# Attention scores and maxima as float32r products on 32 and 34 rows, from one stack in three buffers

## The chip, the cores and the metric

The kernel runs on one core of a Trainium2 chip. The metric is the device time of one execution in microseconds (us); lower is better.

## What is computed

One transformer layer on x of shape (4, 1024, 128): attention with 16 heads of 8 channels and a rotary embedding, then a feed-forward stage in which each token goes to the best of eight experts. Cut to what matters here:

```python
def _L0_attn_ref(x, Wq, Wk, Wv, Wo):          # x is the layer-normed input
    ...
    q = q * cos - jnp.roll(q, 1, axis=-1) * sin
    k = k * cos - jnp.roll(k, 1, axis=-1) * sin
    ...
    scores = jnp.einsum('bhqd,bhkd->bhqk', q, k) / math.sqrt(hd)   # hd = 8
    attn = jax.nn.softmax(scores, axis=-1)
    ctx = jnp.einsum('bhqk,bhkd->bhqd', attn, v)
    ...
x = x + _L0_attn_ref(_layernorm(x, axis=-1), ...)
x = x + _L0_ffn_ref(_layernorm(x, axis=-1), ...)    # argmax over 8 experts, gelu FFN of 128 x 512
```

The choice of expert hangs on an argmax, so the scores are wanted at nearly float32 accuracy.

## The kernel before

Four stages follow each other, with a barrier of all engines between: the projection (`project_inputs`), attention (`attend`), `route`, and `expert_ffn`. Each engine has its own program, in the order in which the code is written; semaphores tie them together.

**Projection.** Over four batches: normalize, transpose, project q, k and v, apply the rotary factors on VectorE. Each of q and k is then split into three bf16 pieces (`qk_pieces`) whose sum is the float32 value: VectorE casts the first, POOL subtracts, ScalarE casts the second, POOL subtracts again. That is four POOL subtractions of 128x1024 and two ScalarE casts for each batch. SyncE stores the pieces to `q_parts` and `k_parts`, v to `v_ones`; after batch 1 it also issues the first 12 stack loads.

**Attention.** A head has only 8 channels, so the contraction of a score would use 8 rows. The pieces fill more: a *stack* holds every pairing of a piece of q with a piece of k on its own rows, and one product over these rows sums them all. The stack for the exact scores (`exp_q`, `exp_k`) has 9 pairings x 8 = 72 rows, and 3 rows more which add the negated row maximum ("shift") in three pieces: 75 rows. The stack for the maxima (`max_q`, `max_k`) has 56 rows (7 pairings), twice: from row 0 and from row 64.

There are 16 iterations (4 batches x 4 groups of G = 4 heads). An iteration has 16 steps t. In step t TensorE does, in this order:

- `probs_v`: for each of the four heads, probabilities times v into nine columns of `o_ps` (float32, two records each)
- four score products `score_tile` (128x512 each, into one of three banks `s_ps`), LEAD = 7 tiles ahead; a tile may start when the exponential of the tile three before it is done (`exp_done`)
- two maxima `max_pair` of the *next* iteration, each 128 queries by 1024 keys as two halves `kh` into one of two buffers `m_ps`; the halves use rows 0 and 64, so they lie on different rows of the array.

ScalarE does the four exponentials of a step (`probs`), VectorE the two reductions (`neg_max`). After 16 reductions VectorE transposes the maxima, POOL splits them into bf16 pieces (`split_shift`), and SyncE takes them through memory into the shift rows of the score stack (`store_shift`). The maxima of iteration 0 have no scores to lie beside and are done first, 32 of them. The last iteration has scores and no maxima. SyncE also loads the stacks: 18 transfers and one of v an iteration, into two buffers.

Of the kernel before, what the change touches and what calls it, by code (L numbers as in the profile page):

```python
# [7 lines left out]
F32 = mybir.dt.float32  # L8
U32 = mybir.dt.uint32
I32 = mybir.dt.int32  # L10
BF16 = mybir.dt.bfloat16
ALU = mybir.AluOpType
# [8 lines left out]
P = 128  # L21
# [24 lines left out]
def s_bank(par, n):  # L46

    return (n + par) % SBANKS


def s_last_user(i, par, n):

    if n >= SBANKS:
        return i * (STEPS * G) + (n - SBANKS + 1)
    last = max(m for m in range(STEPS * G) if s_bank(1 - par, m) == s_bank(par, n))
    return (i - 1) * (STEPS * G) + (last + 1)


def attention_ffn(nc, x, wq_t, wk_t, wv_t, wo_t, rope, ident, wr, br, w1, b1, w2, b2, tie, before, spare, plan, tokens, out):

    q_parts = nc.dram_tensor("q_parts", (PIECES, NIT, HD, G, S), BF16).ap()
    k_parts = nc.dram_tensor("k_parts", (PIECES, NIT, HD, G, S), BF16).ap()
    v_ones = nc.dram_tensor("v_ones", (NIT, P, TILES * G * VW), F32).ap()
    ctx_raw = nc.dram_tensor("ctx_raw", (2 * NIT, P, HALF), F32).ap()
    shift_rows = nc.dram_tensor("shift_rows", (2, PIECES, QUAD, P), BF16).ap()
# [3 lines left out]
    with ExitStack() as ctx:  # L69
# [15 lines left out]
        with ExitStack() as of_attention:  # L85
            def stack(name, n):
                return [of_attention.enter_context(nc.sbuf_tensor(f"{name}{p}", [P, n, S], BF16)) for p in range(2)]


            stacks = (stack("max_q", G), stack("max_k", G), stack("exp_q", G), stack("exp_k", G))  # L90
            v_sb = [of_attention.enter_context(nc.sbuf_tensor(f"v_sb{p}", [P, TILES, G, VW], F32)) for p in range(2)]

            max_in = [of_attention.enter_context(nc.semaphore(f"max_in{p}")) for p in range(2)]
            exp_in = [of_attention.enter_context(nc.semaphore(f"exp_in{p}")) for p in range(2)]

            leaving = [of_attention.enter_context(nc.sbuf_tensor(name, shape, dt)) for name, shape, dt in
                       (("qk_pieces", [P, PIECES, 2, S], BF16), ("v_stage", [P, NG, TILES, G * VW], F32))]
            parts_out = [of_attention.enter_context(nc.semaphore(name)) for name in ("q_parts_out", "k_parts_out")]
            v_out = of_attention.enter_context(nc.semaphore("v_out"))
            project_inputs(nc, x, wq_t, wk_t, wv_t, rope, ident, x_all, ident_sb, stacks, max_in[0], leaving,  # L100
                           parts_out, v_out, q_parts, k_parts, v_ones)
            attend(nc, *stacks, v_sb, max_in, exp_in, parts_out, v_out, q_parts, k_parts, v_ones, shift_rows, ctx_raw,
                   raw, raw_in, route_inputs, route_inputs_in)
# [12 lines left out]
PARTS = 16  # L116
MAX_LOAD = 16 * 12
EXP_LOAD = 16 * 6
VLOAD = 16


def load_max_stacks(sp, q_parts, k_parts, i, q_dst, k_dst, done):

    for half in range(2):
        row = 64 * half
        for a in range(2):
            load_piece(sp, q_parts, a, i, q_dst, row + a * PIECES * HD, PIECES, done)
            load_pieces(sp, k_parts, i, k_dst, row + a * PIECES * HD, done)
        load_piece(sp, q_parts, 2, i, q_dst, row + 2 * PIECES * HD, 1, done)
        load_piece(sp, k_parts, 0, i, k_dst, row + 2 * PIECES * HD, 1, done)  # L130


def load_exp_stacks(sp, q_parts, k_parts, i, q_dst, k_dst, done):

    for a in range(PIECES):
        load_piece(sp, q_parts, a, i, q_dst, a * PIECES * HD, PIECES, done)
        load_pieces(sp, k_parts, i, k_dst, a * PIECES * HD, done)


def load_piece(sp, parts, a, i, dst, row, times, done):  # L140

    src = parts[a, bass.ds(i, 1)].rearrange("o c j s -> c o (j s)").to_broadcast([HD, times, G * S])
    sp.dma_start(dst[row:row + times * HD].rearrange("p j s -> p (j s)"), src).then_inc(done, 16)


def load_pieces(sp, parts, i, dst, row, done):

    src = parts[:, bass.ds(i, 1)].rearrange("a o c j s -> (o c) a (j s)")
    sp.dma_start(dst[row:row + PIECES * HD].rearrange("p j s -> p (j s)"), src).then_inc(done, 16)
# [37 lines left out]
def project_inputs(nc, x, wq_t, wk_t, wv_t, rope, ident, x_all, ident_sb, stacks, max_in0, leaving, parts_out, v_out,  # L187
                   q_parts, k_parts, v_ones):

    with ExitStack() as ctx:  # L190
# [20 lines left out]
        qk_rest = sb("qk_rest", [P, 2, S])  # L211
        qk_pieces, v_stage = leaving
# [18 lines left out]
        piece0_done = sem("piece0_done")  # L231
        rest_done = sem("rest_done")
        piece1_done = sem("piece1_done")
        piece2_done = sem("piece2_done")
# [4 lines left out]
        def _(sp):  # L239
# [9 lines left out]
            def batch(b):  # L249

                for t, parts in enumerate((q_parts, k_parts)):
                    sp.wait_ge(piece0_done, 2 * b + t + 1)
                    sp.wait_ge(piece1_done, 2 * b + t + 1)
                    sp.wait_ge(piece2_done, 2 * b + t + 1)
                    sp.dma_start(parts[:, bass.ds(b * NG, NG)].rearrange("a g c j s -> (g c j) a s"),
                                 qk_pieces[:, :, t, :]).then_inc(parts_out[t], PARTS)
# [8 lines left out]
            max_q, max_k = stacks[0:2]  # L265
            for t in range(2):
                sp.wait_ge(parts_out[t], PARTS)
            load_max_stacks(sp, q_parts, k_parts, 0, max_q[0], max_k[0], max_in0)
# [4 lines left out]
        def _(pool):  # L273
# [3 lines left out]
            def batch(b):  # L277
                for t in range(2):

                    pool.wait_ge(piece0_done, 2 * b + t + 1)  # L280

                    pool.wait_ge(piece2_done, 2 * b)
                    nc.gpsimd.tensor_tensor(qk_rest[:, t, :], qk_rot[:, t, :], qk_pieces[:, 0, t, :],
                                            ALU.subtract).then_inc(rest_done, 1)
                for t in range(2):
                    pool.wait_ge(piece1_done, 2 * b + t + 1)
                    nc.gpsimd.tensor_tensor(qk_pieces[:, 2, t, :], qk_rest[:, t, :], qk_pieces[:, 1, t, :],
                                            ALU.subtract).then_inc(piece2_done, 1)
# [4 lines left out]
            for n, exp_k in enumerate(stacks[3]):  # L293
                nc.gpsimd.memset(exp_k[64:96, :, :], 1.0).then_inc(shift_ones, 1)
# [6 lines left out]
        def _(dve):  # L301
# [9 lines left out]
            def batch(b):  # L311
                for t, done in enumerate((q_done, k_done)):
                    dve.wait_ge(done, b + 1)

                    dve.wait_ge(rest_done, 2 * b)
# [4 lines left out]
                    nc.vector.tensor_copy(qk_pieces[:, 0, t, :], qk_rot[:, t, :]).then_inc(piece0_done, 1)  # L320
# [16 lines left out]
        def _(act):  # L337
# [5 lines left out]
            def batch(b, last=False):  # L343
# [12 lines left out]
                for t in range(2):  # L356
                    act.wait_ge(rest_done, 2 * b + t + 1)
                    nc.scalar.copy(qk_pieces[:, 1, t, :], qk_rest[:, t, :]).then_inc(piece1_done, 1)
# [36 lines left out]
def attend(nc, max_q, max_k, exp_q, exp_k, v_sb, max_in, exp_in, parts_out, v_out, q_parts, k_parts, v_ones, shift_rows,  # L395
# [7 lines left out]
    with ExitStack() as ctx:  # L403
# [14 lines left out]
        neg_rest = sb("neg_rest", [P, 2, QUAD])  # L418
        zero_row = sb("zero_row", [P, QUAD])
        neg_pieces = sb("neg_pieces", [P, 2, PIECES, QUAD], BF16)  # L420

# [9 lines left out]
        zero_set = sem("zero_set")  # L431
# [13 lines left out]
        SHIFT_LOAD = 16  # L445
        SHIFT_STORE = 16 * PIECES

        def store_shift(sp, m, hf, par):

            sp.wait_ge(neg_split, 2 * m + hf + 1)  # L450
            for a in range(PIECES):
# [3 lines left out]
            sp.dma_start(exp_q[par][PRODUCTS:SCORE_ROWS, :, hf * HALF:(hf + 1) * HALF],  # L455
                         shift_rows[hf, :, 0:16].rearrange("a (j c) q -> a j (c q)", j=G)).then_inc(shift_in[hf], 16)

        @block.sync
        def _(sp):
# [4 lines left out]
            load_exp_stacks(sp, q_parts, k_parts, 0, exp_q[0], exp_k[0], exp_in[0])  # L464
            sp.dma_start(v_sb[0][:].rearrange("p c j w -> p (c j w)"), v_ones[0]).then_inc(exp_in[0], VLOAD)
            load_max_stacks(sp, q_parts, k_parts, 1, max_q[1], max_k[1], max_in[1])
            store_shift(sp, 0, 0, 0)

            def iteration(i, par, last=False):
                store_shift(sp, i, 1, par)  # L470
                if not last:

                    sp.wait_ge(m_free, 2 * M_HALF * (i + 1))
                    load_max_stacks(sp, q_parts, k_parts, (i + 2) % NIT, max_q[par], max_k[par], max_in[par])

                    if not (isinstance(i, int) and i == 0):
                        sp.wait_ge(pv_done, STEPS * i)
                    load_exp_stacks(sp, q_parts, k_parts, i + 1, exp_q[1 - par], exp_k[1 - par], exp_in[1 - par])
                    sp.dma_start(v_sb[1 - par][:].rearrange("p c j w -> p (c j w)"),
# [842 lines left out]
```

## Time and profile before

| | |
|---|---|
| time, median of 3 runs | 1081.06 us (1080.55 to 1081.82) |
| the profiled execution: its own time | 1077.89 us |
| its span in the profile | 1075.3 us |
| TensorE (PE) busy | 88% |
| VectorE (DVE) busy | 74% |
| ScalarE (ACT) busy | 61% |
| POOL busy | 14% |
| HBM | 95 GB/s over the span |

A busy share is an average over the four stages; what counts for a change in attention is who waits for whom there. PEld is TensorE's weight load, which precedes each product and may lie beside an earlier one. A product's time in the profile runs from its issue to its modelled end, so products that follow each other overlap in it: their cost is the distance from one start to the next.

### The profile page before, as it was taken

To read this page: it belongs to the slowest core of one execution; us is meant where nothing else is said; L and a number is where in the kernel's file an instruction comes from. 1 tells how busy PE (TensorE), PEld (TensorE's weight loads), DVE (VectorE), ACT (ScalarE), POOL (GpSimd) and SP (SyncE) were. 2 spreads that over 40 slices of the span, in tenths; PEclk is the share of its full clock that TensorE was granted. 3 is DMA by queue.
4 is the path that set the end of the run, shared out by engine and by line. 5 is a ranking of instruction groups with operands and counts; after the bars stand their busy time and mean duration, and the time that the engine had idled before them with its cause. 6 is when DMAs were issued, how large, how long until landed. Compare 5 with 4: busy or idle time off the path is not lost. (4 is left out here: it accounts for less than half of the span.)

```text
span 1075.3 us, 20019 instructions
## 1 busy us (share of the span) xinstructions
PE 942.2 (88%) x5185; PEld 316.0 (29%) x5186; DVE 797.0 (74%) x1174; ACT 659.5 (61%) x1212; POOL 153.2 (14%) x274
## 2 busy tenths in 40 slices
PE   3635899999999999999999999999997577549996
PEld 2310122222222222222222222222212466426664
DVE  7829788888888888888888888888840456636664
ACT  2320588888888888888888888888886111023331
POOL 4540000000000000000000000000000133314443
PEclk9765799999999999999999999999999566569999
DMA  3554223141331413314133141331430943132221
GB/s 108 185 194 131 69 63 104 49 130 50 90 102 49 129 48 92 101 50 129 49 92 99 51 129 48 92 97 53 129 104 26 340 125 121 39 92 74 69 66 35
DMA packets 62172, 102.24 MB, mean 95 GB/s; under 512 B 19914, under 2 KB 40781, under 8 KB 55904
## 3 DMA queue, kind: packets, MB, share of 16 engines
q1 hardware_dynamic: 58752, 95.06, 31.0%
q0 software_dynamic: 2816, 6.32, 1.6%
q10 hardware_dynamic: 576, 0.53, 0.2%
q8 instruction: 13, 0.21, 0.1%
q14 instruction: 15, 0.12, 0.0%
HBM read 76.55 MB, written 25.84 MB: 95 GB/s over the span
## 5 line engine op out<-in xcount | busy, mean ns | idle before, releaser
L542 DVE TENSOR_REDUCE neg_max<-m_ps 128x1 f32<-128x1024 f32 x512 | 601.9, 1220 | 102.6 <-PE m_ps L604 101.1
L578 ACT ACTIVATE probs<-s_ps 128x512 f32<-128x512 f32 x1024 | 577.5, 599 | 158.5 <-PE s_ps L623 138.4
L623 PE MATMUL s_ps<-exp_q,exp_k 75*128 75x512 bf16 x1024 | 353.1, 389 | 3.6 <-ACT probs L578 3.6
L634 PE MATMUL o_ps<-probs,v_sb 128*9 128x512 f32 x2048 | 268.6, 596 | 0.9 <-ACT probs L578 0.7
L604 PE MATMUL m_ps<-max_k,max_q 56*128 56x512 bf16 x1024 | 206.8, 401 | 30.0 <-DVE neg_max L542 16.4
L623 PEld LDWEIGHTS s_ps<-exp_q,exp_k 75*128 75x128 bf16 x1024 | 78.2, 97 | 343.1 <-ACT probs L578 286.1
L517 POOL TENSOR_TENSOR neg_pieces<-neg_t,zero_row 128x32 bf16<-128x32 f32 x32 | 8.0, 250 | 676.5 <-DVE neg_t L548 676.5
L604 PEld LDWEIGHTS m_ps<-max_k,max_q 56*128 56x128 bf16 x1024 | 49.5, 93 | 154.7 <-DVE neg_max L542 86.0
L634 PEld LDWEIGHTS o_ps<-probs,v_sb 128*9 128x9 f32 x2048 | 30.4, 88 | 106.6 <-ACT probs L578 90.5
L1174 DVE TENSOR_TENSOR pre<-h_ps,b_sb 128x512 f32<-128x512 f32 x40 | 27.7, 692 | 45.5 <-PE h_ps L1228 45.5
L1207 ACT COPY x_t<-xt_ps 128x128 f32<-128x128 f32 x40 | 10.6, 265 | 71.6 <-PE xt_ps L1236 71.6
L1228 PE MATMUL h_ps<-w_sb,x_t 128*128 x80 | 46.4, 663 | 8.1 <-issue 5.6
L1157 POOL DMA_INDIRECT out<-final,row_res x40 | 39.9, 998 | 21.0 <-POOL gate_pool L1154 16.6
L1254 PE MATMUL y_ps<-w_sb,hid_t 128*128 x320 | 42.5, 276 | 0.3 <-issue 0.2
L381 PE MATMUL qk_ps<-xn_t,wqk_sb 128*128 128x512 f32 x32 | 24.7, 943 | 16.7 <-ACT xn_t L347 16.7
L1254 PEld LDWEIGHTS y_ps<-w_sb,hid_t 128*128 128x128 f32 x320 | 38.9, 192 | 0.7 <-issue 0.7
L1214 ACT ACTIVATE hid<-pre 128x512 f32<-128x512 f32 x40 | 25.2, 630 | 21.7 <-DVE pre L1174 21.7
L974 PE MATMUL ct_ps<-ident_sb,raw 128*128 128x128 f32 x128 | 25.9, 388 | 13.0 <-DMA raw<-ctx_raw 9.4
L798 POOL DMA_INDIRECT sorted_rows<-rows,slot x32 | 31.2, 976 | 9.0 <-issue 8.1
L974 PEld LDWEIGHTS ct_ps<-ident_sb,raw 128*128 128x128 f32 x128 | 24.8, 213 | 14.3 <-DMA raw<-ctx_raw 9.7
L811 DVE CAST before_sb<-before_f 128x256 bf16<-128x256 f32 x1 | 0.3, 294 | 38.3 <-PEq L403 38.3
L1182 DVE COPY hid_t<-ht_ps 128x512 f32<-128x512 f32 x40 | 27.3, 681 | 0.3 <-PE ht_ps L1244 0.3
(117 smaller groups left out, 479.1 us busy)
## 6 DMA issues: line engine op xcount, KB each, us to landing
max_q<-q_parts SPq DMA_DIRECT2D x68, 192.0 KB
max_k<-k_parts SPq DMA_DIRECT2D x68, 192.0 KB
exp_q<-q_parts SPq DMA_DIRECT2D x48, 192.0 KB
exp_k<-k_parts SPq DMA_DIRECT2D x48, 192.0 KB
ctx_raw<-ctx_sb SPq DMA_DIRECT2D x32, 256.0 KB, 3.1
raw<-ctx_raw SPq DMA_DIRECT2D x8, 1024.0 KB, 5.9
q_parts<-qk_pieces SPq DMA_DIRECT2D x4, 768.0 KB, 3.5
k_parts<-qk_pieces SPq DMA_DIRECT2D x4, 768.0 KB, 3.6
```

What stands on the lines that cost most here:

```text
L542: nc.vector.tensor_reduce(neg_max[:, hf, col:col + 1], m_ps[u % 2][:], mybir.AxisListType.XY, ALU.max, negate=True).then_inc(m_free, 1)
L578: nc.scalar.activation(probs[t % 2][:, j, :], s_ps[s_bank(par, n)][:], ACT.Exp, scale=QK_SCALE).then_inc(exp_done, 1)
L604: last = nc.tensor.matmul(m_ps[u % 2][:, kh, :], max_q[par][rows, j, qc * P:(qc + 1) * P], max_k[par][rows, j, kh * HALF:(kh + 1) * HALF], ...
L623: nc.tensor.matmul(s_ps[s_bank(par, n)][:], exp_k[par][0:SCORE_ROWS, j, kc * P:(kc + 1) * P], exp_q[par][0:SCORE_ROWS, j, hf * HALF:(hf + ...
L634: last = nc.tensor.matmul(o_ps[j * QUAD:j * QUAD + VW, :], v_sb[par][:, kc, j, :], probs[t % 2][:, j, :], start=(kc == 0), stop=(kc == TIL ...
L798: nc.gpsimd.indirect_dma_start(sorted_rows, bass.IndirectOffsetOnAxis(ap=slot[h][:, c:c + 1], axis=0), rows[h][:, c, :], None).then_inc(se ...
L974: last = nc.tensor.transpose(ct_ps[:, c * NG + g, :], raw[h][:, g, c * P:(c + 1) * P], ident_sb[:])
L1157: nc.gpsimd.indirect_dma_start(out, bass.IndirectOffsetOnAxis(ap=token, axis=0), final[p][:], None, bounds_check=B * S - 1, oob_is_err=Fal ...
L1174: nc.vector.tensor_tensor(pre[p % 2][:], h_ps[p % 2][:], b1_sb[:, bass.ds(e, 1), :].rearrange("p o f -> p (o f)"), ALU.add).then_inc(pre_r ...
L1182: nc.vector.tensor_copy(hid_t[p % 2][:], ht_ps[p % 2][:]).then_inc(ht_copied, 1)
L1228: nc.tensor.matmul(h_ps[p % 2][:], x_t[p][:], w1_sb[:, bass.ds(e, 1), :].rearrange("p o f -> p (o f)"), start=True, stop=True).then_inc(h_ ...
L1254: last = nc.tensor.matmul(y_ps[p % 2][:, 0:D], hid_t[p % 2][:, f, :], w2_sb[:, bass.ds(e, 1), f, :].rearrange("p o d -> p (o d)"), start=( ...
```

## The change

q and k are split into two float32 pieces instead of three bf16 ones: a high one by masking the lower 12 bits, and the rest. All four pairings make 4 x 8 = 32 rows, and this one stack serves maxima (32 rows) and scores (34 rows, with two pieces of the shift). Of a group's four heads the even ones lie on rows from 0, the odd ones on rows from 64. Both products are read as float32r. Three buffers of the stack (and of v) replace two of each kind. A step issues its eight half-size products in an order written by hand. The maxima of iteration 0 are issued in blocks of two maxima: both first halves, then both second halves. POOL splits the shift by a multiplication with 4097 and three subtractions.

```diff
-PIECES = 3
+PIECES = 2
 PRODUCTS = PIECES * PIECES * HD
 SCORE_ROWS = PRODUCTS + PIECES
-MAX_ROWS = (2 * PIECES + 1) * HD
+HI_MASK = 0xFFFFF000
+STACKS = 3
...
+def load_stack(sp, q_parts, k_parts, v_ones, i, q_dst, k_dst, v_dst, done):
+
+    for jj in range(2):
+        for a in range(PIECES):
+            row = 64 * jj + a * PIECES * HD
+            rows = slice(row, row + PIECES * HD)
+            q_src = q_parts[a, bass.ds(i, 1), jj].rearrange("o c pr s -> c o (pr s)").to_broadcast([HD, PIECES, PAIRS * S])
+            sp.dma_start(q_dst[rows].rearrange("p pr s -> p (pr s)"), q_src).then_inc(done, 16)
+            k_src = k_parts[:, bass.ds(i, 1), jj].rearrange("b o c pr s -> (o c) b (pr s)")
+            sp.dma_start(k_dst[rows].rearrange("p pr s -> p (pr s)"), k_src).then_inc(done, 16)
+    sp.dma_start(v_dst[:].rearrange("p c j w -> p (c j w)"),
+                 v_ones[bass.ds(i, 1)].rearrange("o p f -> (o p) f")).then_inc(done, 16)
...
                     dve.wait_ge(parts_out[t], b * PARTS)
-                    nc.vector.tensor_copy(qk_pieces[:, 0, t, :], qk_rot[:, t, :]).then_inc(piece0_done, 1)
+                    nc.vector.tensor_scalar(qk_hi[:, t, :].bitcast(U32), qk_rot[:, t, :].bitcast(U32), HI_MASK, None,
+                                            ALU.bitwise_and).then_inc(hi_done, 1)
...
-                for t in range(2):
-                    act.wait_ge(rest_done, 2 * b + t + 1)
-                    nc.scalar.copy(qk_pieces[:, 1, t, :], qk_rest[:, t, :]).then_inc(piece1_done, 1)
...
-            def max_pair(m, par, hf, u, prev=True):
+            def max_half(m, r, hf, u, kh, prev=True):
 
                 qc, j = 4 * hf + u // G, u % G
-                if prev or u >= 2:
+                if kh == 0 and (prev or u >= 2):
 
                     pe.wait_ge(m_free, 2 * M_HALF * m + M_HALF * hf + u - 1)
-                for kh in range(2):
-                    rows = slice(64 * kh, 64 * kh + MAX_ROWS)
-                    last = nc.tensor.matmul(m_ps[u % 2][:, kh, :], max_q[par][rows, j, qc * P:(qc + 1) * P],
-                                            max_k[par][rows, j, kh * HALF:(kh + 1) * HALF], start=True, stop=True)
-                last.then_inc(m_ready, 1)
+                rows = slice(64 * (j % 2), 64 * (j % 2) + PRODUCTS)
+                inst = nc.tensor.matmul(m_ps[u % 2][:, kh, :], q_st[r][rows, j // 2, qc * P:(qc + 1) * P].bitcast(F32R),
+                                        k_st[r][rows, j // 2, kh * HALF:(kh + 1) * HALF].bitcast(F32R),
+                                        start=True, stop=True)
+                if kh == 1:
+                    inst.then_inc(m_ready, 1)
...
-                nc.tensor.matmul(s_ps[s_bank(par, n)][:], exp_k[par][0:SCORE_ROWS, j, kc * P:(kc + 1) * P],
-                                 exp_q[par][0:SCORE_ROWS, j, hf * HALF:(hf + 1) * HALF],
+                rows = slice(64 * (j % 2), 64 * (j % 2) + SCORE_ROWS)
+                nc.tensor.matmul(s_ps[s_bank(r, n)][:], k_st[r][rows, j // 2, kc * P:(kc + 1) * P].bitcast(F32R),
+                                 q_st[r][rows, j // 2, hf * HALF:(hf + 1) * HALF].bitcast(F32R),
                                  start=True, stop=True).then_inc(s_ready, 1)
...
+                    top(0, 0)
+                    score(0)
+                    top(0, 1)
+                    score(1)
+                    score(2)
+                    top(1, 0)
+                    top(1, 1)
+                    score(3)
...
-            for u in range(2 * M_HALF):
-                max_pair(0, 0, u // M_HALF, u % M_HALF, prev=u >= M_HALF)
+            for hf in range(2):
+                for u in range(0, M_HALF, 2):
+                    for kh in range(2):
+                        for n in range(2):
+                            max_half(0, 0, hf, u + n, kh, prev=hf > 0)
```

TensorE's program, one step in mid-kernel. Before (`m_ps` a maximum's halves, `s_ps` scores, `o_ps` the probability products):

```order
L634 MATMUL o_ps<-probs,v_sb 9x512 [waits exp_done]
L634 MATMUL o_ps<-probs,v_sb 9x512 x3
L623 MATMUL s_ps<-exp_q,exp_k 128x512 [waits exp_done]
L604 MATMUL m_ps<-max_k,max_q 128x512 [waits m_free]
L604 MATMUL m_ps<-max_k,max_q 128x512
```

then once more a score and two halves, and two scores. With the change, the same step:

```order
L601 MATMUL o_ps<-probs,v_sb 9x512 [waits exp_done]
L601 MATMUL o_ps<-probs,v_sb 9x512 x3
L570 MATMUL m_ps<-k_st,q_st 128x512 [waits m_free]
L590 MATMUL s_ps<-q_st,k_st 128x512 [waits exp_done]
L570 MATMUL m_ps<-k_st,q_st 128x512
L590 MATMUL s_ps<-q_st,k_st 128x512 [waits exp_done] x2
L570 MATMUL m_ps<-k_st,q_st 128x512 [waits m_free]
L570 MATMUL m_ps<-k_st,q_st 128x512
L590 MATMUL s_ps<-q_st,k_st 128x512 [waits exp_done]
```

The first half of a maximum moved ahead of the first score, and the halves of the first maximum now have a score between them.

TensorE's program at the start of attention, the maxima of iteration 0. Before, after the first rows:

```order
L604 MATMUL m_ps<-max_k,max_q 128x512 x3
L604 MATMUL m_ps<-max_k,max_q 128x512 [waits m_free]
L604 MATMUL m_ps<-max_k,max_q 128x512
```

and with the change:

```order
L570 MATMUL m_ps<-k_st,q_st 128x512 x3
L570 MATMUL m_ps<-k_st,q_st 128x512 [waits m_free] x2
L570 MATMUL m_ps<-k_st,q_st 128x512 x2
```

Two waits now follow each other, and the products that complete the two maxima come behind both.

## Rows read from the trace of the kernel before

**Rows 1.** The page: TensorE's share, and its granted clock in 40 slices (tenths)

```profile
PE 942.2 (88%) x5185; PEld 316.0 (29%) x5186; DVE 797.0 (74%) x1174; ACT 659.5 (61%) x1212; POOL 153.2 (14%) x274
PEclk9765799999999999999999999999999566569999
```

**Rows 2.** Busy time by stretch: PE, PEld, DVE, ACT, POOL, clock, DMA share, GB/s

```profile
130.00:800.00 670.00, 669.23 (x3823) 146.75 (x3815) 563.39 (x503) 553.15 (x989) 29.69 (x120) 1.00 0.31 85
```

**Rows 3.** Timeline of one step: start us, us, engine, line, count [idle before]

```profile
402.55 0.10 PEld L623 LDWEIGHTS s_ps<-exp_q,exp_k 75*128 75x128 bf16 x1 [0.86 <-ACT probs L578]
402.55 0.39 PE L623 MATMUL s_ps<-exp_q,exp_k 75*128 75x512 bf16 x1
402.87 0.10 PEld L604 LDWEIGHTS m_ps<-max_k,max_q 56*128 56x128 bf16 x2 [0.23 <-DVE neg_max L542]
402.88 0.39 PE L604 MATMUL m_ps<-max_k,max_q 56*128 56x512 bf16 x2
402.98 2.37 ACT L578 ACTIVATE probs<-s_ps 128x512 f32<-128x512 f32 x4 [0.43 <-PE s_ps L623]
403.20 0.39 PE L623 MATMUL s_ps<-exp_q,exp_k 75*128 75x512 bf16 x1
403.31 2.36 DVE L542 TENSOR_REDUCE neg_max<-m_ps 128x1 f32<-128x1024 f32 x2 [0.45 <-PE m_ps L604]
403.52 0.39 PE L604 MATMUL m_ps<-max_k,max_q 56*128 56x512 bf16 x2
403.84 0.61 PE L623 MATMUL s_ps<-exp_q,exp_k 75*128 75x512 bf16 x2
404.38 0.12 PEld L634 LDWEIGHTS o_ps<-probs,v_sb 128*9 128x9 f32 x8 [0.42 <-ACT probs L578]
404.38 1.04 PE L634 MATMUL o_ps<-probs,v_sb 128*9 128x512 f32 x8
405.35 0.10 PEld L623 LDWEIGHTS s_ps<-exp_q,exp_k 75*128 75x128 bf16 x1 [0.86 <-ACT probs L578]
```

**Rows 4.** Groups by form, 150 to 780 us: busy, mean ns, idle before, releaser

```profile
L542 DVE TENSOR_REDUCE neg_max<-m_ps 128x1 f32<-128x1024 f32 x450 | 530.3, 1220 | 92.3 <-PE m_ps L604 90.9
L578 ACT ACTIVATE probs<-s_ps 128x512 f32<-128x512 f32 x900 | 510.5, 598 | 110.2 <-PE s_ps L623 91.4
```

**Rows 5.** Timeline: the first score of the first and of the last step with maxima

```profile
119.01 0.61 PE L623 MATMUL s_ps<-exp_q,exp_k 75*128 75x512 bf16 x1
...
789.41 0.39 PE L623 MATMUL s_ps<-exp_q,exp_k 75*128 75x512 bf16 x1
```

**Rows 6.** Float32 weight loads of 128 columns in `expert_ffn`: one tile's durations, then timeline

```profile
L1254 PEld LDWEIGHTS y_ps<-w_sb,hid_t x120: 190/192/192, 1000.1 to 1039.5; 128*128 128x128 f32 x120
...
1024.96 0.97 PEld L1254 LDWEIGHTS y_ps<-w_sb,hid_t 128*128 128x128 f32 x8
1025.07 1.06 PE L1254 MATMUL y_ps<-w_sb,hid_t 128*128 x8
```

**Rows 7.** Timeline of one step of the last iteration, without maxima

```profile
794.59 0.82 PE L623 MATMUL s_ps<-exp_q,exp_k 75*128 75x512 bf16 x3
795.02 2.06 ACT L578 ACTIVATE probs<-s_ps 128x512 f32<-128x512 f32 x4 [0.31 <-PE s_ps L623]
795.67 0.39 PE L623 MATMUL s_ps<-exp_q,exp_k 75*128 75x512 bf16 x1 [0.26 <-ACT probs L578]
795.99 1.05 PE L634 MATMUL o_ps<-probs,v_sb 128*9 128x512 f32 x8
796.97 0.82 PE L623 MATMUL s_ps<-exp_q,exp_k 75*128 75x512 bf16 x3
```

**Rows 8.** Timeline: POOL's last subtractions, the first maxima of iteration 0

```profile
72.45 4.20 POOL L287 TENSOR_TENSOR qk_pieces<-qk_rest,qk_pieces 128x1024 bf16<-128x1024 f32 x2 [0.24 <-ACT qk_pieces L358]
...
78.31 1.04 PE L604 MATMUL m_ps<-max_k,max_q 56*128 56x512 bf16 x4 [13.64 <-PEq L190]
...
79.03 18.19 DVE L542 TENSOR_REDUCE neg_max<-m_ps 128x1 f32<-128x1024 f32 x16
```

More of the change, by code:

```diff
@@ L11 @@
 BF16 = mybir.dt.bfloat16
+F32R = mybir.dt.float32r
 ALU = mybir.AluOpType
@@ L113, in attention_ffn @@
         expert_ffn(nc, ident_sb, w1_sb, w2_sb, b1_sb, b2_sb, sorted_rows, row0, expert, out)
[L116 to L149, printed above, removed]
+PARTS = 16 * PIECES
+STACK_LOAD = 16 * 9
+def load_stack(sp, q_parts, k_parts, v_ones, i, q_dst, k_dst, v_dst, done):
[9 more added lines that the diff above has]
+                 v_ones[bass.ds(i, 1)].rearrange("o p f -> (o p) f")).then_inc(done, 16)
 NORM_STEPS = 7
@@ L263, in _ @@
             batch(1)
-            max_q, max_k = stacks[0:2]
             for t in range(2):
                 sp.wait_ge(parts_out[t], PARTS)
-            load_max_stacks(sp, q_parts, k_parts, 0, max_q[0], max_k[0], max_in0)
+            sp.wait_ge(v_out, 16)
+            for i in range(2):
+                load_stack(sp, q_parts, k_parts, v_ones, i, q_st[i], k_st[i], v_sb[i], stack_in[i])
             with sp.Fori(2, B) as b:
@@ L454, in store_shift @@
             sp.wait_ge(shift_out[hf], SHIFT_STORE * (m + 1))
-            sp.dma_start(exp_q[par][PRODUCTS:SCORE_ROWS, :, hf * HALF:(hf + 1) * HALF],
-                         shift_rows[hf, :, 0:16].rearrange("a (j c) q -> a j (c q)", j=G)).then_inc(shift_in[hf], 16)
+            for jj in range(2):
+                row = 64 * jj + PRODUCTS
+                src = shift_rows[hf, :, 0:16].rearrange("a (pr jj c) q -> jj a pr (c q)", pr=PAIRS, jj=2)[jj]
+                sp.dma_start(q_st[r][row:row + PIECES, :, hf * HALF:(hf + 1) * HALF], src).then_inc(shift_in[hf], 16)
         @block.sync
@@ L463, in _, with iteration @@
             sp.wait_ge(v_out, 16 * B)
-            load_exp_stacks(sp, q_parts, k_parts, 0, exp_q[0], exp_k[0], exp_in[0])
-            sp.dma_start(v_sb[0][:].rearrange("p c j w -> p (c j w)"), v_ones[0]).then_inc(exp_in[0], VLOAD)
-            load_max_stacks(sp, q_parts, k_parts, 1, max_q[1], max_k[1], max_in[1])
             store_shift(sp, 0, 0, 0)
[L469 to L476, printed above, removed]
+            def iteration(i, r, first=False, loads=True, last=False):
+                store_shift(sp, i, 1, r)
+                if loads:
+                    n = (r + 2) % STACKS
+                    if not first:
                         sp.wait_ge(pv_done, STEPS * i)
-                    load_exp_stacks(sp, q_parts, k_parts, i + 1, exp_q[1 - par], exp_k[1 - par], exp_in[1 - par])
-                    sp.dma_start(v_sb[1 - par][:].rearrange("p c j w -> p (c j w)"),
-                                 v_ones[bass.ds(i + 1, 1)].rearrange("o p f -> (o p) f")).then_inc(exp_in[1 - par], VLOAD)
+                    load_stack(sp, q_parts, k_parts, v_ones, i + 2, q_st[n], k_st[n], v_sb[n], stack_in[n])
                 sp.wait_ge(ctx_copied, 2 * i + 1)
@@ L484, in iteration @@
                 if not last:
-                    store_shift(sp, i + 1, 0, 1 - par)
+                    store_shift(sp, i + 1, 0, (r + 1) % STACKS)
                 sp.wait_ge(ctx_copied, 2 * i + 2)
                 sp.dma_start(ctx_raw[bass.ds(2 * i + 1, 1)].rearrange("o p s -> (o p) s"), ctx_sb[1][:]).then_inc(ctx_out[1], 16)
-            iteration(0, 0)
-            with sp.Fori(0, NIT // 2 - 1) as pair:
-                iteration(2 * pair + 1, 1)
-                iteration(2 * pair + 2, 0)
+            iteration(0, 0, first=True)
+            with sp.Fori(0, (NIT - 4) // STACKS) as turn:
+                for n in range(1, STACKS + 1):
+                    iteration(STACKS * turn + n, n % STACKS)
+            iteration(NIT - 3, (NIT - 3) % STACKS)
             for dst, src in route_inputs:
@@ L498, in _ @@
                 load_raw(sp, ctx_raw, 0, h, raw, raw_in)
-            iteration(NIT - 1, 1, last=True)
+            iteration(NIT - 2, (NIT - 2) % STACKS, loads=False)
+            iteration(NIT - 1, (NIT - 1) % STACKS, loads=False, last=True)
             sp.wait_ge(route_inputs_in, 16 * len(route_inputs))
@@ L568, in copy_ctx, with iteration @@
                 nc.scalar.copy(ctx_sb[hf][:], o_ps[:]).then_inc(ctx_copied, 1)
-            def iteration(i, par, first=False):
+            def iteration(i, r, first=False):
                 for t in range(STEPS):
@@ L587, in _ @@
             iteration(0, 0, first=True)
-            with act.Fori(0, NIT // 2 - 1) as pair:
-                iteration(2 * pair + 1, 1)
-                iteration(2 * pair + 2, 0)
-            iteration(NIT - 1, 1)
+            with act.Fori(0, NIT // STACKS) as turn:
+                for n in range(1, STACKS + 1):
+                    iteration(STACKS * turn + n, n % STACKS)
             copy_ctx(NIT - 1, 1)
@@ L633, in probs_v, with iteration @@
                 for j in range(G):
-                    last = nc.tensor.matmul(o_ps[j * QUAD:j * QUAD + VW, :], v_sb[par][:, kc, j, :],
+                    last = nc.tensor.matmul(o_ps[j * QUAD:j * QUAD + VW, :], v_sb[r][:, kc, j, :],
                                             probs[t % 2][:, j, :], start=(kc == 0), stop=(kc == TILES - 1))
                 last.then_inc(pv_done, 1)
-            def iteration(i, par, first=False, last=False):
+            def iteration(i, r, loaded, first=False, last=False):
+                nxt = (r + 1) % STACKS
@@ L639, in iteration, with score @@
                 for t in range(STEPS):
-                    hf = t // TILES
-                    probs_v(i, par, t, first)
-                    for k in range(G):
+                    hf, u = t // TILES, 2 * (t % TILES)
+                    probs_v(i, r, t, first)
+                    def score(k):
                         n = G * t + LEAD + k
                         if not (last and n >= TILES_PER_IT):
-                            score_tile(i, par, n)
-                        if k < 2 and not last:
-                            if t == 0 and k == 0:
-                                pe.wait_ge(max_in[1 - par], (i + 2 + par) * (MAX_LOAD // 2))
-                            max_pair(i + 1, 1 - par, hf, 2 * (t % TILES) + k)
@@ L652, in _, with top @@
-            pe.wait_ge(max_in[0], MAX_LOAD)
-            for u in range(2 * M_HALF):
-                max_pair(0, 0, u // M_HALF, u % M_HALF, prev=u >= M_HALF)
+                            score_tile(i, r, n)
+                    def top(n, kh):
+                        if not last:
+                            if t == 0 and n == 0 and kh == 0:
+                                pe.wait_ge(stack_in[nxt], STACK_LOAD * loaded)
+                            max_half(i + 1, nxt, hf, u + n, kh)
+                    top(0, 0)
@@ L656, in _ @@
                 score_tile(0, 0, n)
-            iteration(0, 0, first=True)
-            with pe.Fori(0, NIT // 2 - 1) as pair:
-                iteration(2 * pair + 1, 1)
-                iteration(2 * pair + 2, 0)
-            iteration(NIT - 1, 1, last=True)
+            iteration(0, 0, 1, first=True)
+            with pe.Fori(0, (NIT - 1) // STACKS - 1) as turn:
+                for n in range(1, STACKS + 1):
+                    iteration(STACKS * turn + n, n % STACKS, turn + (n + 1) // STACKS + 1)
@@ L664, in load_raw @@
+            for i in range(NIT - STACKS, NIT):
+                iteration(i, i % STACKS, (i + 1) // STACKS + 1, last=i == NIT - 1)
 def load_raw(sp, ctx_raw, b, h, raw, raw_in):
@@ L1269, in rope_table @@
     table[1::2] = -np.sin(angles).T
-    return np.tile(np.repeat(table, G, axis=0), (NG, 1))
+    return np.tile(np.repeat(table, PAIRS, axis=0), (2 * NG, 1))
 def plan_constants():
```

125 lines of the change are left out of this document (58 added, 67 removed).

## Prediction

> **What bounds the kernel now.** I read the page's busy shares first, then the timeline of one step in mid-kernel, then the waits by group, the weight loads elsewhere, and the two stretches where scores or maxima run alone. The page gives TensorE 88% busy and a granted clock in nine tenths or more for the whole attention stage [rows 1], and in the stretch 130 to 800 us TensorE is busy 669 of 670 us at clock 1.00, while VectorE and ScalarE are not [rows 2]. Attention is therefore where the change acts, and its unit is the step: four scores, two maxima (each two half products) and one group of probability products, per step of `iteration`. There are 15 iterations with maxima of 16 steps each, 240 steps; the first begins at 119.01 and the last at 789.41 [rows 5], 670.4 us for 239 steps, 2.805 us a step.
>
> The timeline of a step shows where 2.80 us go [rows 3]. Issue to issue on TensorE: score 0.32 (402.55 to 402.87), both halves of a maximum 0.33, score 0.32, both halves 0.32, two scores 0.54, the probability products 0.97 (404.38 to 405.35). Two scores in a row take 0.22 each once the first is loaded (0.61 for both against 0.39 for one), so a stream of 512 columns is about 0.216. The two halves of a maximum, on rows 0 to 55 and 64 to 119, cost one such stream and not two: they run side by side. Each change of shape costs 0.10 more than the stream: 75 rows to 56, back, and to the nine-column products, where the load is of nine columns only (0.97 again contains 0.11 of it). There are six changes a step, 0.6 us. VectorE needs 2.36 for its two maxima and waits 0.45; ScalarE's four exponentials leave it waiting 0.43 [rows 3, 4]. TensorE sets the end, and shape changes are its largest loss.
>
> **The change, part by part.** *Products.* Per step there are still four scores and four half maxima, now float32r, 34 and 32 rows high, on rows from 0 or 64 by the parity of the head. The order, with the first row of each, is: maximum (0), score (64), maximum (0), score (0), score (64), maximum (64), maximum (64), score (0). Hence at best score 0 lies beside the first half maximum, two scores lie side by side, and score 3 lies beside the last half: five streams instead of six.
>
> But in the built program a maximum is a tile of 32x128 and a score one of 64x128, since 34 rows are more than 32. They are not one shape. I count six changes of shape before or between these products (into the first maximum from the probability products, then maximum-score, score-maximum, maximum-score, score-maximum, maximum-score) and a seventh into the probability products, where there were six in all.
>
> *What a stream costs.* The trace has no float32r product. Below: the bf16 stream, 0.216. Above: a float32 product, two records; four of them side by side take 0.97 with all loads, 0.43 a record [rows 3]. The program has one load and one product for each float32r product, two of each for float32; so I take 0.216.
>
> *What a weight load costs.* The bf16 score load of 128 columns takes 0.10 [rows 3]; a float32 load of 128 columns 0.192, and eight follow each other in 0.97, 0.11 apart with the last one's tail [rows 6]. The nearest row for 4-byte weights is the latter. Hidden, either costs nothing; behind a change of shape it is exposed, and I take 0.10 + (0.192 - 0.10) = 0.19 for each, with 0.10 as the lower bound. The Trainium skill (TensorE: Matmul & The Clock Gate, section Weight-path perf modes) says that the fast weight load is off for FP32; by that rule the load alone would be 128/1.2 = 107 ns longer than nothing, and the rows' difference of 0.09 agrees.
>
> *The sum of a step if every change of shape empties the array:* three single products (maximum, score, maximum) 3 x (0.19 + 0.216) = 1.22; two scores side by side, the second 0.11 later, 0.19 + 0.11 + 0.216 = 0.52; two halves on the same rows 0.19 + 2 x 0.216 = 0.62; the last score 0.41; the probability products unchanged, 0.97. Total 3.73, against 2.80: +0.93 us, times 240 = **+222 us**. With loads at the lower bound it is 7 x 0.216 + 6 x 0.10 + 0.02 + 0.97 = 3.10, +71 us.
>
> That a change of shape empties the array is read from rows 3: there every change exposes 0.10, whether the next load has 128 columns or nine. All of them overlap in rows, though; a 32-row tile beside a 64-row tile is not in the trace. The Trainium skill (TensorEngine Tiling (Array Packing), section Key Properties) says that "changing tiling mode (not just tile) drains the TensorE"; by that rule the sum is the +222 above, without it the first rival below.
>
> *First maxima.* `max_half` of iteration 0 now goes in blocks of four: first halves of two maxima, then second halves. The third product, which completes maximum u, stands behind the second, which waits for the reduction of u-1. Before, VectorE took 18.19 us for 16 reductions, 1.14 each, without a gap, and the first reduction began 0.72 after its product was issued (78.31 to 79.03) [rows 8]. Now each pair has a gap of that latency and one load ahead, about 0.9, 15 times: +13 us. Lower bound nothing, if the products were issued early enough; the order excludes that.
>
> *Projection.* POOL does two subtractions of 128x1024 for each batch instead of four, and ScalarE's two casts go. After the last batch the pair of 4.20 us [rows 8] stood ahead of the last stores and the barrier: -4 us. Eighteen transfers of stack loads instead of twelve stand ahead of the stores of batch 2 in SyncE's queue; what POOL saves by then covers most of it. The six memsets of `k_st` lie where POOL waited. I allow 4 us either way.
>
> *Loads in attention.* Eight transfers of 128 KB and one for v replace eighteen and one; three buffers let them go an iteration early. TensorE did not wait for a transfer in this stage before [rows 2, 4], so this is worth nothing; the cover is TensorE's own work. The shift now has two stores and two loads where it had three and one, and six steps of slack.
>
> *Last iteration.* It has no maxima; a step is 2.375 (794.59 to 796.97): score, exponential, the fourth score that waits for its bank, probability products [rows 7]. Two slower loads lie in that chain: 2 x 0.09 x 16 = +3 us.
>
> Sum: 1077.9 (the profiled execution; its span is 1075.3) + 222 - 4 + 13 + 3 = 1312; the median of the runs is 3 above that execution, so 1315. A difference under 0.2% (2 us) can't be told from none.
>
> **The rivals.** *Tiles on other rows are independent (faster).* Only a product whose rows overlap an unlike one waits. Counted from the end of the probability products at 0.97: first maximum streams from 1.16 to 1.37, score 0 beside it 1.27 to 1.48, second half to 1.59; score 1 is exposed, 1.78 to 1.99, score 2 beside it to 2.10; the second maximum is exposed, 2.29 to 2.50 and 2.72, the last score beside its end. Step 2.72, -0.085 x 240 = -20; with the +12 of the other stages 1070, as a median 1073. For it: the two halves of 64 rows did run side by side [rows 3]. Against it: that was one shape. The Trainium skill (TensorE: Matmul & The Clock Gate, section The mechanism) lets a load go ahead when its row group differs from those in flight, which speaks for this rival. Its point of decision is whether score 0 starts 0.1 or 0.4 after the first maximum.
>
> *Independent, and float32r loads are as cheap as bf16's.* Then the chain of the last iteration is the floor, 2.375 plus about 0.03 [rows 7]; VectorE's 2.36 lies just below. -0.395 x 240 = -95, in all 996.
>
> *Shape changes cost, but loads don't (0.10 each).* +71 + 12: 1164 as a median.
>
> *The faster arithmetic does not exist.* If a float32r stream were two passes, 0.43, the seven streams add 1.5 us a step, +360 more. The single product in the program speaks against it.
>
> **Chances.** Array emptied, dear loads: 0.41. Emptied, cheap loads: 0.13. Independent tiles near 1073: 0.34, of which a quarter ends slower than before, as the +13 outweighs it. Independent and cheap: 0.07. Two passes or worse: 0.05. The forecast is the first case, 1315, with its own range 1270 to 1340. Cases of both signs are likely, so the range for 8 in 10 goes from 1050 to 1340. Faster: 0.36; within 0.2%: 0.05; slower: 0.59.
>
> **What the profile would show.** Right: a step of 3.6 to 3.8 us, score 0 issued about 0.4 after the first maximum, loads of m_ps and s_ps near 190 ns, reductions of the first maxima in pairs with a gap near 0.9, ScalarE and VectorE waiting over 1 us a step. Wrong if both products start within 0.15 of each other, if a step is under 2.8, or if loads are 100 ns.

## The result and the profile after

The kernel with the change takes 2021.15 us (median of four runs, 2020.57 to 2022.5), against 1080.8 us before in the same comparison: a ratio of 1.871, 95% interval 1.867 to 1.875. Of 33 more executions of the kernel before, taken beside the experiments below, two took 1201.63 and 1283.64 us at a mean granted clock of 0.72 and 0.64 instead of 0.91, and the ratios leave them out. The change is slower, as forecast, but by 940 us where I had forecast 234, and far outside the range. The page after, its lines on TensorE's share and its granted clock:

```profile
PE 1879.2 (93%) x5185; PEld 673.7 (33%) x5186; DVE 816.7 (40%) x1174; ACT 658.0 (33%) x1204; POOL 142.8 (7%) x270
PEclk9555555555555555555555555555555555556699
```

TensorE is busier than before (93% against 88%) and its granted clock is five tenths, 1.2 GHz, from the second slice to the end of attention, where it had been nine tenths or more for nearly all of attention [rows 1]. The window over most of attention (columns as in [rows 2]) gives it exactly:

```profile
160.00:1700.00 1540.00, 1535.70 (x3740) 477.59 (x3742) 579.28 (x497) 547.01 (x965) 29.24 (x116) 0.50 0.07 18
```

One step of the timeline after, to be read beside [rows 3]:

```profile
804.13 0.79 PE L570 MATMUL m_ps<-k_st,q_st 32*128 32x512 f32 x1
804.85 0.28 PEld L590 LDWEIGHTS s_ps<-q_st,k_st 34*128 34x128 f32 x1 [0.44 <-issue]
804.85 0.79 PE L590 MATMUL s_ps<-q_st,k_st 34*128 34x512 f32 x1
805.57 0.79 PE L570 MATMUL m_ps<-k_st,q_st 32*128 32x512 f32 x1
806.29 0.79 PE L590 MATMUL s_ps<-q_st,k_st 34*128 34x512 f32 x2
807.01 1.22 PE L570 MATMUL m_ps<-k_st,q_st 32*128 32x512 f32 x2
808.16 0.79 PE L590 MATMUL s_ps<-q_st,k_st 34*128 34x512 f32 x1
808.88 1.89 PE L601 MATMUL o_ps<-probs,v_sb 128*9 128x512 f32 x8
810.70 0.79 PE L570 MATMUL m_ps<-k_st,q_st 32*128 32x512 f32 x1
```

A step is 6.57 us. Maximum and score do not lie side by side, though their rows differ: each starts 0.72 after the one before it. The two scores in the middle, both 34 rows high, do (0.79 for both). The probability products, which the change does not touch, take 1.82 instead of 0.97. That row alone shows what the clock costs: the same instructions take 0.85 us more.

Where the 945 us between the spans (2020.7 and 1075.3) went can be read from starts in the timelines. Attention begins at 76.23 instead of 78.31, -2. From there to the first step it takes 55.8 instead of 40.7 us, +15. The 240 steps take 6.59 on average instead of 2.805, +909. The last iteration takes 57.9 us from its first score to its last group of probability products (1714.14 to 1772.00) instead of 34.6 (792.22 to 826.81), +23; its steps take 4.03 instead of 2.375. Together that is 945.

### The profile page after: what moved, and what is told of

It reads as the page before. It is cut to its first block and busy times, and to the rows that moved or that the text cites. A ratio compares the mean times of both kernels' runs of the same rounds, so it can differ in the third digit from the quotient of the medians.

```text
span 2020.7 us, 19479 instructions
## 1 busy us (share of the span) xinstructions
PE 1879.2 (93%) x5185; PEld 673.7 (33%) x5186; DVE 816.7 (40%) x1174; ACT 658.0 (33%) x1204; POOL 142.8 (7%) x270
## 5 line engine op out<-in xcount | busy, mean ns | idle before, releaser
L510 DVE TENSOR_REDUCE neg_max<-m_ps 128x1 f32<-128x1024 f32 x512 | 625.5, 1224 | 1001.3 <-PE m_ps L570 1001.3
L570 PE MATMUL m_ps<-k_st,q_st 32*128 32x512 f32 x1024 | 701.8, 747 | 41.9 <-PEq L167 22.9
L590 PE MATMUL s_ps<-q_st,k_st 34*128 34x512 f32 x1024 | 602.5, 789 | 3.9 <-ACT probs L546 3.9
L570 PEld LDWEIGHTS m_ps<-k_st,q_st 32*128 32x128 f32 x1024 | 267.3, 295 | 677.3 <-issue 639.8
L601 PE MATMUL o_ps<-probs,v_sb 128*9 128x512 f32 x2048 | 484.8, 1039 | 5.0 <-ACT probs L546 5.0
L590 PEld LDWEIGHTS s_ps<-q_st,k_st 34*128 34x128 f32 x1024 | 218.2, 285 | 406.6 <-ACT probs L546 271.9
L485 POOL TENSOR_TENSOR neg_wide<-neg_t,split_by 128x32 f32<-128x32 f32 x32 | 8.1, 253 | 1598.4 <-DVE neg_t L516 1598.4
L351 PE MATMUL qk_ps<-xn_t,wqk_sb 128*128 128x512 f32 x32 | 20.5, 800 | 8.0 <-ACT xn_t L320 8.0
L1220 PE MATMUL xt_ps<-ident_sb,row_in 128*128 128x128 f32 x40 | 11.4, 285 | 16.1 <-DMA row_in<-sorted_rows 16.1
```

The costliest lines, as they stand in the source:

```text
L510: nc.vector.tensor_reduce(neg_max[:, hf, col:col + 1], m_ps[u % 2][:], mybir.AxisListType.XY, ALU.max, negate=True).then_inc(m_free, 1)
L570: inst = nc.tensor.matmul(m_ps[u % 2][:, kh, :], q_st[r][rows, j // 2, qc * P:(qc + 1) * P].bitcast(F32R), k_st[r][rows, j // 2, kh * HALF ...
L590: nc.tensor.matmul(s_ps[s_bank(r, n)][:], k_st[r][rows, j // 2, kc * P:(kc + 1) * P].bitcast(F32R), q_st[r][rows, j // 2, hf * HALF:(hf + ...
L601: last = nc.tensor.matmul(o_ps[j * QUAD:j * QUAD + VW, :], v_sb[r][:, kc, j, :], probs[t % 2][:, j, :], start=(kc == 0), stop=(kc == TILES ...
```

## Experiments

Theory A was formed on the result: the clock stays low because few rows of the array work (32 to 34 of 128; before, 75 and 2 x 56). Its rivals are B, that the gaps at the changes of shape keep it down, and C, that float32r products do not raise it. Later came D, that the clock is lost at a stall and not regained. The runs on 34 rows in one shape, on 64 rows in one shape, with first maxima in the old order, with loops written out and with the second stack loaded later were executed four to ten times each; the other five are single executions.

**One shape, 34 rows.** The maxima read the shift rows of the stack too, zeroed by `load_stack`, so that their tile becomes 64x128.

```diff
+M_ROWS = 34
...
-                rows = slice(64 * (j % 2), 64 * (j % 2) + PRODUCTS)
+                rows = slice(64 * (j % 2), 64 * (j % 2) + M_ROWS)
```

> The changed kernel, but the maxima are products over 34 rows too (the two shift rows of q are zeroed by the stack load, so the maxima keep their values): every score and maximum is then a 64x128 tile, and nothing but the probability products changes the shape. Theory A (the clock stays at 1.2 GHz because few rows of the array work, 32 to 34 of 128): the granted clock stays 0.50; only the drains go, a step goes from 6.57 to about 4.3 us, the time to about 1480 us. Theory B (the gaps at the six changes of shape keep the clock down): the clock rises to 1.00, a step is about 2.65, the time about 1075 us. Theory C (float32r products do not raise the clock): as A, 0.50.

Measured: 1428.56 us, ratio 1.322 (1.319 to 1.325).

```profile
PEclk9855555555555555555555555555555555666999
```

A step is 4.03 us. Its first maximum and first score now start together:

```profile
604.76 0.79 PE L580 MATMUL m_ps<-k_st,q_st 34*128 34x512 f32 x1
604.77 0.79 PE L600 MATMUL s_ps<-q_st,k_st 34*128 34x512 f32 x1
```

So unlike shapes had kept them apart: two more rows are worth 590 us. But the clock stays at 0.50 with no change of shape left except at the probability products. B alone fails. A and C are left, and the next run parts them.

**One shape, 64 rows.** The same with both slices 64 rows high (`M_ROWS` and `S_ROWS` 64); in the added rows q is zero and k is one.

> As the run on 34 rows, but every score and maximum runs over 64 rows, of which the rows 34 to 63 multiply zeros by ones, so the values stay. One shape, twice the rows at work. Theory A: the clock rises to 1.00 where it stayed at 0.50 with 34 rows; a step of about 2.65, about 1075 us. Theory B: 1.00 in both. Theory C: 0.50 in both, about 1480 us.

Measured: 1076.78 us, ratio 0.998 (0.996 to 1.000).

```profile
PEclk9865589999989999899998999999999566569999
404.26 0.50 PE L580 MATMUL m_ps<-k_st,q_st 64*128 64x512 f32 x1
404.26 0.50 PE L600 MATMUL s_ps<-q_st,k_st 64*128 64x512 f32 x1
...
406.86 0.50 PE L580 MATMUL m_ps<-k_st,q_st 64*128 64x512 f32 x1
```

The instructions, their order and their count are those of the run on 34 rows, and so is the tile, 64x128; only the height differs, and the clock rises. All ten executions had a mean clock of 0.89 to 0.90 over the span, all four on 34 rows 0.57. The step is 2.60 us. C fails: these are float32r. Since the added rows of q hold zeros, what counts is not that the added products are other than zero. This pair of runs is the strongest evidence for A.

**Grouped.** The change with the four halves ahead of the four scores.

```diff
                     top(0, 0)
+                    top(0, 1)
+                    top(1, 0)
+                    top(1, 1)
                     score(0)
-                    top(0, 1)
                     score(1)
                     score(2)
-                    top(1, 0)
-                    top(1, 1)
                     score(3)
```

> The changed kernel with its 32-row maxima and 34-row scores, but the four half maxima of a step stand together ahead of the four scores: three changes of shape a step instead of seven. Theory A: clock 0.50, a step of about 4.7 us, about 1570 us. Theory B: fewer gaps, the clock may rise to 1.00, a step under 3.0, under 1150 us. Theory C: as A.

Measured: 1690.73 us, clock 0.50 all through attention, a step of 5.18. Fewer changes of shape save 330 us and don't raise the clock. The step is longer than I expected because the last score, no longer between maxima, waits for the first exponential.

**The kernel before on few rows.**

```diff
-                    rows = slice(64 * kh, 64 * kh + MAX_ROWS)
+                    rows = slice(64 * kh, 64 * kh + 32)
...
-                nc.tensor.matmul(s_ps[s_bank(par, n)][:], exp_k[par][0:SCORE_ROWS, j, kc * P:(kc + 1) * P],
-                                 exp_q[par][0:SCORE_ROWS, j, hf * HALF:(hf + 1) * HALF],
+                nc.tensor.matmul(s_ps[s_bank(par, n)][:], exp_k[par][0:34, j, kc * P:(kc + 1) * P],
+                                 exp_q[par][0:34, j, hf * HALF:(hf + 1) * HALF],
```

> The kernel before, bf16, its order of products and its loads untouched, but a half maximum runs over 32 rows instead of 56 and a score over the first 34 rows instead of 75: it leaves out the lesser pairings and the shift. As many changes of shape as before (six a step). Theory A: the clock falls from 1.00 to 0.50 in the attention stage, a step goes from 2.80 to about 5 us, the time to about 1600 us. Theories B and C: the clock stays 1.00 and the time at 1080 us.

Measured: 1606.72 us; a step is 4.94 (602.40 to 607.34). The window from 150 to 1300 us is at 0.50 throughout.

```profile
PEclk9655555555555555555555555555555555665999
602.40 0.60 PE L623 MATMUL s_ps<-exp_q,exp_k 34*128 34x512 bf16 x1
...
607.34 0.60 PE L623 MATMUL s_ps<-exp_q,exp_k 34*128 34x512 bf16 x1
```

Here the products are bf16, and the old order, the loads and the number of shape changes stay, yet the clock falls from 1.00 to 0.50 on fewer rows. So the low clock does not need float32r, and A holds in both directions. Two limits remain. The tiles shrink with the rows (75 rows do not fit in a tile of 64, 34 do), which the pair of runs before this one does not have. And this is one execution; its mean clock, 0.557, is below the lowest of the kernel before, 0.638.

**Unlike shapes on many rows.** This is the one-shape kernel on 64 rows, but with the scores over all 128 (`rows = slice(0, 2 * S_ROWS)`).

> The changed kernel's order of products, but maxima run over 64 rows and scores over all 128 (both stacks of a pair of heads at once, so the scores are sums over two heads: the output leaves the single head's scores out). As many changes of shape as in the change, at many rows at work. It tests the step that I had summed for the high clock. Theory A: clock 1.00; a product after a change of shape costs 0.19 + 0.216: step 3 x 0.405 + (0.19 + 2 x 0.216) twice + 0.405 + 0.97 = 3.83 us, the time about 1330 us. If an exposed float32r load costs 0.10 only: 3.3 us, 1200 us. Theory B (the gaps at changes of shape hold the clock down): clock 0.50, a step near 7 us, over 2050 us.

Measured: 1599.15 us, between the two forecasts, since the clock was high for only part of attention:

```profile
PEclk9657999999555599855999755555999999665999
253.60 0.50 PE L580 MATMUL m_ps<-k_st,q_st 64*128 64x512 f32 x1
254.03 0.49 PE L600 MATMUL s_ps<-q_st,k_st 128*128 128x512 f32 x1
...
257.60 0.50 PE L580 MATMUL m_ps<-k_st,q_st 64*128 64x512 f32 x1
```

At the high clock a step is 4.00 us (253.60 to 257.60) and a product after a change of shape 0.43, where I had summed 3.83 and 0.41: an exposed float32r load costs 0.21, not 0.19, and six of them make 0.12 of the difference. At the start of attention the clock rose near 140 us, at the end of seven scores in a row of one shape. It was lost at each of three stalls of TensorE (2.6 to 3.0 us, before 400.09, 665.39 and 897.38) and stayed at 0.50 for about 160, 85 and 220 us. TensorE was busy all through these stretches, with the same products that ran at 1.00 before and after. In the one-shape kernel on 64 rows it came back within 10 us of each stall. So B has a part after all: the changes of shape do not pull a high clock down, but with them a low one can stay low for long, at many rows too. What ends such a stretch is not shown, and the number of rows alone does not decide the clock at every moment.

**The change's shapes, scores on 64 rows.**

> The changed kernel with its shapes (maxima 32x128, scores 64x128, seven changes of shape a step), but a score works on 64 rows instead of 34 (zeros times ones), a maximum still on 32. If the clock rises, this is the change's own step at the high clock, and I expect 3.73 us and about 1310 us. If it stays at 0.50, the step is the change's, 6.57 us, and the time 2020 us. Theory A gives no sharp forecast between them; I expect the low clock, since the drains also take streaming time away.

Measured: 2015.55 us, with a clock of 0.50 and a step of 6.57 as long as there are maxima: more rows in the scores alone are not enough beside 32-row maxima and seven shape changes. Which of the two holds the clock down there, this run does not tell. Its last iteration has no maxima and only two changes of shape a step, and there the clock rises, near 1738. In the change's last iteration, the same products on 34 rows, it stays at 0.50 to the end. One window of ten microseconds in this run:

```profile
1745.00:1755.00 10.00, 8.40 (x48) 2.49 (x48) 0.00 (x0) 8.44 (x17) 0.00 (x0) 1.00 0.07 26
```

and in the run of the change:

```profile
1745.00:1755.00 10.00, 9.48 (x34) 2.32 (x27) 0.00 (x0) 4.87 (x10) 0.00 (x0) 0.50 0.07 26
```

TensorE is the less busy of the two where the clock is high. This again is height alone.

**First maxima in the old order**, on the one-shape kernel of 64 rows:

```diff
-                for u in range(0, M_HALF, 2):
-                    for kh in range(2):
-                        for n in range(2):
-                            max_half(0, 0, hf, u + n, kh, prev=hf > 0)
+                for u in range(M_HALF):
+                    for kh in range(2):
+                        max_half(0, 0, hf, u, kh, prev=hf > 0)
```

> The one-shape kernel on 64 rows, with the maxima of iteration 0 issued one maximum after the other, as before the change. The gap of 0.89 us between pairs of reductions should go: 15 x 0.89 = 13 us less than the one-shape kernel on 64 rows, about 1064 us.

Measured: 1067.6 us, ratio 0.989 (0.986 to 0.991). That is 9 us of the 13: of the 0.89 us between two pairs of reductions 0.18 are left, since the products still run at the low clock there.

**Loops written out.** On top of the run before, the hardware loops `pe.Fori` and `act.Fori` over three iterations a turn become Python loops, so that TensorE's and ScalarE's programs have no jump back in attention.

> As the run before it, and TensorE's and ScalarE's loops over three iterations are written out in full. The one-shape kernel stood still for about 5 us three times, at the ends of a turn of these loops, and lost its high clock for 5 to 8 us each time. Theory: it is the jump back in a long program that stalls; without it 3 x 8 = 25 us go, about 1040 us. Rival: the stall is elsewhere (a transfer or the shift that is late), and the time stays at 1064 us.

Measured: 1045.14 us, ratio 0.969 (0.966 to 0.971), 22 us less. The stall in the one-shape kernel and the clock with unrolled loops:

```profile
312.73 1.90 PE L611 MATMUL o_ps<-probs,v_sb 128*9 128x512 f32 x8 [3.27 <-issue]
```
```profile
135.00:760.00 625.00, 622.52 (x3828) 260.75 (x3824) 569.15 (x509) 515.22 (x989) 30.10 (x119) 1.00 0.18 47
```

It was the end of a loop turn: TensorE waited for nothing that the profile shows, then ran at 0.50 for some microseconds. Without the loops the clock is 1.00 for 625 us. ScalarE stood still at the same place, 2.13 us before 306.84, and its loop was written out too, so the run does not divide the 22 us between the two. Why a jump back costs this is not shown.

**Second stack loaded after the projection.** On top of the run before, half of the loads ahead of batch 2's stores move behind the projection.

> As the one-shape kernel on 64 rows with unrolled loops, but the second stack is loaded after the projection and the zero rows are stored ahead of batch 1: 11 transfers instead of 22 stand ahead of the stores of batch 2, for which VectorE waited 20.4 us before the last batch. The first maxima began at 86.2 us; I expect about 9 us less, near 78, and 1036 us in all. Rival: the stores land late for another reason, and the time stays at 1045 us.

Measured: 1032.39 us, ratio 0.957 (0.955 to 0.960); the first maxima begin at 73.25 instead of 86.25, 13 us where I expected 9. This version takes 4.3% less than the kernel before and 49% less than the change.

**The change itself, unrolled, first maxima in the old order.**

> The change as it was made, on 32 and 34 rows, with the maxima of iteration 0 in the old order and TensorE's and ScalarE's loops written out. Theory A (few rows at work): the clock stays at 0.50 and the time is 2021 - 13 = about 2005 us. Rival D (the clock is lost at the stalls of the loops and not regained): it rises to 1.00 at some time in attention, a step is about 3.8 us there, and the time falls towards 1350 us.

Measured: 2006.22 us, at 0.50 from 160 to 1700 us. D is out: TensorE is busy for all of these 1540 us, and there is no high clock to lose. In every run the first maxima are at 0.50, so the runs show where the clock rises from there. Whether products on 32 and 34 rows would keep a clock that is already high is not shown.

## Why the prediction was wrong

Each step of the prediction in turn:

- *Array emptied at each change of shape, 32x128 beside 64x128*: right. Maximum and score are 0.72 apart, and start together once both are 64x128 tiles. The Trainium skill (TensorEngine Tiling (Array Packing), section Key Properties) says that changing the tiling mode drains TensorE, and the trace agrees: the same two products are 0.72 us apart with unlike tiles and 0.01 apart with like ones. The first rival, independent tiles, is out. The prediction looked for 0.4 us between first maximum and score 0; the rest of the 0.72 is the low clock.
- *The structure of the step*: right. At the low clock a pair on the same rows is 1.15 and a single product 0.72, so the stream is 0.43, twice 0.216, and the exposed load 0.29. Two half maxima, two single scores and the two scores side by side, each behind a change of shape, are 5 x 0.72; with 1.15 and 1.82 that is 6.57, as measured.
- *Weight load, 0.19*: 0.21 at the high clock (the unlike shapes on many rows), 0.29 at the low one. A small miss, +0.1 us a step at the high clock. The prediction calls its estimate of 107 ns for a whole load and the 0.09 of its rows in agreement; that was no test, since 0.09 is the difference between two loads.
- *What a stream costs*: this is the step that failed. "So I take 0.216", and with it "the probability products unchanged, 0.97", took durations from a stretch at clock 1.00 and with them, unsaid, that clock. float32r in one pass was right (0.50 for product and exposed latency at clock 1.00, like the bf16 product's 0.39 plus the slower load). But the clock is a result of the change, not a constant: products on 32 and 34 rows left it at 1.2 GHz, and every stream doubled, the probability products' too. The step is 6.57 instead of 3.73, and 2.84 x 240 = 682 of the 706 us by which 2021 exceeds 1315; most of the rest is the last iteration. The 3.73 itself was never measured, as no run has the change's step at the high clock; the nearest one was summed as 3.83 and took 4.00.
- *First maxima*: +13 forecast from a gap of 0.9; the gap measured 0.89. The stretch grew by 15.
- *Projection*: -4 forecast, -2 measured. VectorE waited 16.0 us for the store of q's pieces before the last batch, where it had waited 5.0, so more transfers ahead of the stores cost part of what POOL saved. Moving half of them was worth 13 us in the kernel on 64 rows, which has 22 of them; in the change, with 18, it was not tried.
- *Last iteration*: +3 forecast, +23 measured, the clock again.
- *Rivals*: none of them had the clock, and the result is beyond the dearest, two passes (1315 + 360). The prediction quoted the granted clock twice and did not ask what had made it high. Its chances don't add up either: the cases that end slower sum to 0.675 (0.41, 0.13, 0.05 and a quarter of 0.34), not 0.59.

The Trainium skill (TensorE: Matmul & The Clock Gate, section What's actually happening) says that the gate is set by how busy TensorE has recently been. Read as time, the rule would put this kernel at the high clock: it was busy 1535.7 of 1540 us at 0.50. What the runs of 34 and 64 rows differ in is how many rows of the array work. The measurement decides.

## What to carry to other kernels

Before costing a product on fewer rows, ask whether TensorE's clock stays: a dense stream of thin products ran at 1.2 GHz, and padding with rows of zeros, once all tiles were alike, brought 2.4 GHz back. On TensorE the padding costs no time: behind a stall, at the low clock, the products of a step on 64 rows start as far apart as on 34 (2.21 us from the first maximum to the probability products). Its price here lay in the projection, where the zero rows have to be stored and loaded and attention began at 86 instead of 76 us. Products meant to lie side by side must have like tiles; look at the tile that the built program gives them, since 32 and 34 rows are not alike. Durations from a profile hold at the clock of their stretch only.

## What was not expected of the hardware

- Zeros count: rows 34 to 63 multiplied zeros by ones, and in one shape they took the clock from 0.50 to 0.97 on average and the time from 1428.56 to 1076.78 us.
- At the end of a loop turn of three iterations TensorE stood still for 2.6 to 3.3 us and then ran some microseconds at half clock; without the loops of TensorE and ScalarE the kernel was 22 us faster.
- The same busy stream ran at either clock: with unlike shapes on 64 and 128 rows it was at 1.00 from 146 to 390 us, at 0.50 from 405 to 555 and at 1.00 from 565 to 655.
- Two products on different rows with like tiles load side by side as well: both start at 404.26, and both take 0.50.
